# Local attention: maximum units of one query block and two heads, and the window's values as one product over 128 rows

### Which function is being tuned?

```python
# first attention: 16 heads of 8, window of 32 keys, T = 512
Q, K, V = proj(Wq, bq), proj(Wk, bk), proj(Wv, bv)
scores = einsum('bhqd,bhkd->bhqk', Q, K) / sqrt(8)
allowed = (col <= row) & (row - col < 32)
scores = where(allowed, scores, -inf)
attn = softmax(scores, axis=-1)
out = einsum('bhqk,bhkd->bhqd', attn, V)
return out @ Wo.T + bo
```

### What was edited?

A maximum unit now covers one query block and two heads of the group in place of two query blocks and one head: one mask product and one product of up to 320 columns. The reduction writes its two results to two neighbouring columns of `mxs`. The values of the 32 keys in front come from one product per block over 128 rows, with `vp` laid out block diagonal (a 128x128 matrix for each group and block, cleared once), in place of four products on 32x16 tiles. The value array's inner width `VC` goes from 16 to 32, and the arena grows from 8704 to 12288 floats a partition.

```diff
--- before.py
+++ after.py
@@ -23,7 +23,7 @@
 ST = P // HG
 QR = 3 * DH
 QROWS = HG * QR
-VC = 16
+VC = 32
 XC = D + 1
 E = 8
 WIN = 32
@@ -50,7 +50,7 @@
 NMX, NSC = 3, [2, 3]
 PTR = 8
 UB, YB, XB = 0, 4, 6
-ARENA = max(XRING * BJ * XC + 2560 + YRING * 256, 8704)
+ARENA = max(XRING * BJ * XC + 2560 + YRING * 256, 12288)
 
 
 def build(nc, x, Wq, bq, Wk, bk, Wv, bv, Wo, bo, rw0, w1, w3, w2, lnw, lnb, Wqkv, bqkv, Wproj, bproj,
@@ -170,7 +170,7 @@
         vt = view(0, NV).rearrange("p (r b h c) -> p r b h c", r=2, b=NT, h=NH)
         pT = view(NV, PTR * T).rearrange("p (r q) -> p r q", r=PTR)
         oT = view(NV + PTR * T, 2 * T).rearrange("p (r q) -> p r q", r=2)
-        vp = view(NV + (PTR + 2) * T, 2 * (NT - 1) * NH * VC).rearrange("p (r b h c) -> p r b h c", r=2, b=NT - 1, h=NH)
+        vp = view(NV + (PTR + 2) * T, 2 * (NT - 1) * NG * P).rearrange("p (r b g c) -> p r b g c", r=2, b=NT - 1, g=NG)
         XW = BJ * XC
         xb = view(0, XRING * XW).rearrange("p (r j c) -> p r j c", r=XRING, j=BJ)
         xid = view(0, XRING * XW, I32).rearrange("p (r j c) -> p r j c", r=XRING, j=BJ)
@@ -451,7 +451,7 @@
                     if n >= 2:
                         sp.wait_ge(s_pv, group(a, n - 2, NG - 1))
                     for j in range(HG):
-                        sp.dma_start(vp[ST * j:ST * (j + 1), n % 2, :, j:NH:HG], vt[P - WIN:P, n % 2, 0:NT - 1, j:NH:HG])\
+                        sp.dma_start(vp[ST * j:ST * (j + 1), n % 2, :, :, ST * j:ST * j + 16], vt[P - WIN:P, n % 2, 0:NT - 1, j:NH:HG, 0:16])\
                           .then_inc(s_vw[n % 2], 16)
 
                 for t in range(-4, SEQS):
@@ -627,13 +627,12 @@
                            start=True, stop=True).then_inc(s_ms, 1)
                         return
                     o = PS[:, MX0 + u % NMX, 0:2 * KB]
-                    mm(o, identb[:], flat(maskq[:, 2 * part:2 * part + 2]), start=True, stop=False)
-                    for i in range(2):
-                        b = 2 * part + i
-                        lo = 0 if b else WIN
-                        ins = mm(o[:, i * KB + lo:(i + 1) * KB], q3[r, m % 2, p // HG, b * P:(b + 1) * P],
-                                 strip(a, m, p)[r, b * P - WIN + lo:(b + 1) * P], start=False, stop=i == 1)
-                    ins.then_inc(s_ms, 1)
+                    g, b = p // HG, p % HG
+                    lo = 0 if b else WIN
+                    mm(o, identb[:], maskq[:, b].unsqueeze(1).broadcast_to([P, 2, KB]), start=True, stop=False)
+                    mm(o.rearrange("p (j k) -> p j k", k=KB)[:, :, lo:], q3[r, m % 2, g, b * P:(b + 1) * P],
+                       kzw[r, (m * NG + g) % KR, 2 * part:2 * part + 2, b * P - WIN + lo:(b + 1) * P],
+                       start=False, stop=True).then_inc(s_ms, 1)
 
                 def scores(s, p, part):
                     if p % HG == 0 and part == 0:
@@ -697,11 +696,8 @@
                                pT[:, (u + j) % PTR, b * P:(b + 1) * P], start=b == 0, stop=False,
                                tile_position=(0, ST * j))
                     for b in range(1, NT):
-                        for j in range(HG):
-                            o = slice(ST * j, ST * (j + 1))
-                            ins = mm(PS[ST * j:ST * j + VC, PVB, b * P:b * P + WIN], vp[o, s % 2, b - 1, g * HG + j],
-                                     pT[o, (u + HG) % PTR, (b - 1) * WIN:b * WIN], start=False, stop=b == NT - 1,
-                                     tile_position=(ST * j, ST * j))
+                        ins = mm(PS[:, PVB, b * P:b * P + WIN], vp[:, s % 2, b - 1, g],
+                                 pT[:, (u + HG) % PTR, (b - 1) * WIN:b * WIN], start=False, stop=b == NT - 1)
                     ins.then_inc(s_pv, 1)
 
                 def bias(o, k, n):
@@ -1114,6 +1110,8 @@
                 for k in range(XRING):
                     pool.wait_ge(s_ysc[k], block_done(fc, (NBLK - 1 - k) // XRING * XRING + k))
                 step(g.memset(vt[:], 0.0))
+                if not a:
+                    step(g.memset(vp[:], 0.0))
                 g.memset(vt[:, :, :, :, DH:DH + 1], 1.0).then_inc(s_one, 1)
                 for t in range(-3, SEQS + 2):
                     if t >= 0 and valid(t + 3):
@@ -1382,7 +1380,8 @@
                         vec.tensor_reduce(mxs[:, m % 2, p % NT, QROWS + col:QROWS + col + 1], PS[:, MX0 + u % NMX], AX, ALU.max)\
                            .then_inc(s_mx, 1)
                     else:
-                        vec.tensor_reduce(mxs[:, m % 2, 2 * part:2 * part + 2, QROWS + p], PS[:, MX0 + u % NMX, 0:2 * KB].rearrange(
+                        col = QROWS + p // HG * HG + 2 * part
+                        vec.tensor_reduce(mxs[:, m % 2, p % HG, col:col + 2], PS[:, MX0 + u % NMX, 0:2 * KB].rearrange(
                             "p (b k) -> p b k", k=KB), AX, ALU.max).then_inc(s_mx, 1)
 
                 def normed(s, gq):
```

### What does the profiler show before the change?

One profiled execution on the slowest core, in us unless ns is written; L12 is line 12 of the kernel. 1 busy time (PEld: TensorE's weight loads), 2 busy tenths in 40 slices (PEclk: granted clock), 3 DMA queues, 4 the chain that ended last, 5 costly groups with the idle time before them and its releaser, 6 DMA issues.

```text
span 3383.1 us, 70265 instructions
## 1 busy us (share of the span) xinstructions
PE 2572.2 (76%) x22942; PEld 1668.4 (49%) x22942; DVE 1769.2 (52%) x5530; ACT 1440.8 (43%) x3050; POOL 1636.1 (48%) x1870
## 2 busy tenths in 40 slices
PE   2229976888888768932279959998999999959991
PEld 1216654666666556622268843333333333327881
DVE  3433325666565433345522248888888888732224
ACT  1113323444444323311135526666666666634550
POOL 5765554566653345546645561534534433134551
PEclk9999997999999889955589979999999999979996
DMA  7122222222222133222122221111111101012225
GB/s 156 43 61 73 79 75 82 70 67 76 72 60 56 29 110 91 78 76 80 54 74 74 74 73 44 39 51 40 48 42 38 55 29 41 18 29 69 74 74 161
DMA packets 264270, 222.57 MB, mean 66 GB/s; under 512 B 66278, under 2 KB 244460, under 8 KB 263404
## 3 DMA queue, kind: packets, MB, share of 16 engines
q1 hardware_dynamic: 229372, 146.98, 16.4%
q0 software_dynamic: 34560, 71.11, 6.3%
HBM read 114.00 MB, written 107.53 MB: 65 GB/s over the span
## 4 chain that ended last, share of the span: by engine, by line
PE 54%; DVE 13%; another core or an unknown queue 9%; issue 8%; DMA 5%; POOL 4%; ACT 3%; SPq 3%; ACTq 0%; DVEq 0%; POOLq 0%
PE PS L498 11%; PE PS L589 11%; PE PS L502 6%; PE PS L678 6%; PE PS L626 5%; PE PS L647 5%; DVE mxs L1382 3%; POOL slot_inputs L1063 3%; ACT arena L826 2%; DMA slot_inputs<-xs,slots 2%; DVE xr L1176 2%; PE PS L696 2%; DVE mxs L1385 1%; PE PS L630 1%
## 5 line engine op out<-in xcount | busy, mean ns | idle before, releaser
L1063 POOL DMA_INDIRECT slot_inputs<-xs,slots x512 | 505.4, 987 | 909.3 <-DVE slots L1247 504.6
L920 ACT ACTIVATE arena<-PS 128x512 f32<-128x512 f32 (+1 forms) x1344 | 700.0, 587 | 401.1 <-PE PS L647 179.9
L1070 POOL DMA_INDIRECT choice_outputs<-arena x568 | 545.6, 960 | 533.1 <-DVE arena L1354 243.8
L1382 DVE TENSOR_REDUCE mxs<-PS 128x1 f32<-128x512 f32 x1024 | 651.5, 685 | 164.6 <-PE PS L626 136.1
L626 PE MATMUL PS<-w,q 96*128 96x512 f16 x1024 | 393.0, 385 | 43.9 <-DVE mxs L1382 40.0
L647 PE MATMUL PS<-q,w 100*128 100x512 f16 x1024 | 387.7, 381 | 17.9 <-ACT arena L920 17.7
L1385 DVE TENSOR_REDUCE mxs<-PS 128x2 f32<-128x320 f32 x512 | 244.9, 489 | 236.9 <-PE PS L634 122.9
L826 ACT ACTIVATE arena<-PS 128x256 f16<-128x256 f32 (+2 forms) x586 | 255.7, 448 | 256.1 <-PE PS L502 147.4
L878 ACT ACTIVATE arena<-PS,b1c 128x256 f32<-128x256 f32 x568 | 223.0, 476 | 257.0 <-PE PS L589 239.5
L1339 DVE TENSOR_TENSOR arena<-PS,arena 128x256 f16<-128x256 f32 x284 | 120.0, 422 | 404.2 <-ACT arena L826 216.1
L589 PE MATMUL PS<-W,arena 128*128 x2272 | 292.2, 282 | 6.4 <-ACT arena L878 6.0
(11 more groups left out here) (180 smaller groups left out, 3868.6 us busy)
## 6 DMA issues: line engine op xcount, KB each, us to landing
arena<-slot_inputs SPq DMA_DIRECT2D x284, 129.0 KB
G<-choice_outputs SPq DMA_DIRECT2D x128, 256.0 KB
qk_parts<-qk SPq DMA_DIRECT2D x64, 256.0 KB, 2.1
q<-qk_parts SPq DMA_DIRECT2D x128, 96.0 KB
choice_outputs<-arena POOLq DMA_INDIRECT x568
slot_inputs<-xs,slots POOLq DMA_INDIRECT x512
qk_parts<-qk SPq DMA_DIRECT2D x64, 128.0 KB, 2.0
W<-qk_parts SPq DMA_DIRECT2D x128, 48.0 KB
```

The source lines that it names most:

```text
L920: activate(pT[:, u % PTR, 0:n], PS[:, SC0 + u % NSC[a], 0:n], ACT.Exp, scale=SCALE).then_inc(s_pe, 1)
L1063: g.indirect_dma_start(Xs, bass.IndirectOffsetOnAxis(ap=slots[:, s, c, k:k + 1], axis=0), xs[:, n % XSR, k], None).then_inc(s_scat[c][n % ...
L1070: g.indirect_dma_start(Yt, bass.IndirectOffsetOnAxis(ap=xid[:, b % XRING, j, D:D + 1], axis=0), yb[:, b % YRING, j], None).then_inc(s_ysc[ ...
L1382: vec.tensor_reduce(mxs[:, m % 2, p % NT, QROWS + col:QROWS + col + 1], PS[:, MX0 + u % NMX], AX, ALU.max)\
```

### How long did it take before?

| | before |
|---|---|
| time, median of 3 | 3394.3 us (3388.91 to 3398.29) |
| profiled execution | 3384.88 us, span 3383.1 us |
| busy in the span | PE 2572.2, DVE 1769.2, ACT 1440.8, POOL 1636.1 us |
| maximum reductions of the local attention (L1385) | 512, 489 ns each |
| 800 to 1100 us: PE L630 waited for DVE L1385 | 20.8 us in 13 waits, longest 2.8 us |
| 800 to 1100 us: PE L652 waited for issue; PE L502 for ACT | 7.2 us; 5.9 us |
| granted clock of 800 to 900, 900 to 1000, 1000 to 1100 us | 0.98, 0.95, 0.98 |

### What did the forecast say?

TensorE was taken to set the pace in most of the first attention stage. The window product's 0.41 us more per group made 26 us over 64 groups, 17 us after waits, plus small clears: 3410 us, range 3388 to 3424.

### Did it help?

Slower: a run takes 1.3% more time than it did.

| | before | after |
|---|---|---|
| time, median | 3390.4 us (3385.58 to 3398.29, 10 runs) | 3435.1 us (3422.57 to 3449.24, 9 runs) |
| ratio | | 1.0127, 95% interval 1.0107 to 1.0146 |
| span of the profiled execution | 3383.1 us | 3434.6 us |
| instructions | 70265 | 66938 |
| granted clock, whole span | 0.915 | 0.903 |

A forecast was written before the change was run, and what follows sets the result against it.

The forecast's parts named there:

- The price of the new product: First attention stage, window product on TensorE: 0.41 us more per group, 26 us over 64 groups.
- The two terms of the prediction, 0.80 and 0.39 us: Window product per group on TensorE: 0.80 us for six new float32 records, 0.39 us for the twelve small products before.
- What the maxima give: Maximum units on TensorE: dropping one weight load and one product from each of 512 units saves almost nothing.
- The rival of the prediction: TensorE paced by instruction supply or loads: 512 dropped pairs save 36 us, about 3375 us; chance of over 0.3% faster 0.10.
- I let a third vanish in those waits: First attention stage: TensorE's waits for VectorE hide a third of the 26 us added, leaving 17 us.
- The larger clears on GpSimd: Clearing the larger arrays on GpSimd: adds a few us at most, mostly behind the first gathers.

### Why was the prediction wrong?

The prediction was 3410 us, within 3388 to 3424, mostly for slower. The kernel became slower, by 44.7 us, and 3435.1 us lies above the range.

**The main cause.** The three full-array float32 products for the values of the 32 keys in front hold TensorE for 0.69 us per group of four heads, where twelve products on four tiles side by side held it for 0.29 us. In 64 groups that is 25.6 us on the engine that sets the pace of the stage, and the longer stage then ran more of its time at the half clock level. With this half of the change alone the kernel was 49.4 us slower; with the whole change but the product put back on four tiles it was level (ratio 1.0008, 0.9992 to 1.0024).

**The price of the new product: right at the full clock level only.** It was worked out from the router's logits, which have the same float32 loads: 0.133 us a record, six records, 0.41 us more per group, 26 us in all. The trace after shows 0.69 us for six records, 0.115 us each, and 0.40 us more than the 0.29 us of the twelve small ones. The two terms of the prediction, 0.80 and 0.39 us, were busy times with the end of the last record in them, each 0.1 us above the time from start to start; in their difference this drops out. Over both clock levels the busy time of a group grew by more, from 0.39 to 1.01 us. The mean record lasts 310 ns, and it would have been wrong to multiply that; starts, not durations, give the price. The Trainium skill, in "TensorE: Matmul & The Clock Gate", section "LDWEIGHTS (loading the stationary operand)", puts a load at its number of columns divided by 1.2, in ns, whatever the number of rows; for 128 columns that is an estimate of 107 ns, and the trace agrees at the full clock level, with 115 ns from one float32 record to the next; at the half level the six records took 1.31 us, 218 ns each. With both operands read as bfloat16 the same three products took 0.09 us and the kernel was 20.4 us faster than before; by the Trainium skill, same page, section "Weight-path perf modes — Fast Weight Load (FWL) and DoubleRow", a full load of 128 columns that is not float32 goes faster, and the 0.03 us a record of this run is in line with it, though the run changed the passes together with the loads and does not tell them apart.

**What the maxima give: right in the trace, slightly off in time.** The prediction said that one product of 320 columns in place of two of 160 saves almost nothing, since the pair already streams by its columns. A unit took 0.28 us before and after. Alone, the new units made the kernel 6.6 us faster (ratio 0.9976, 0.9963 to 0.9989), which the prediction had at zero; what they come from no run shows. The rival of the prediction, 0.07 us saved for each of 512 dropped pairs, 36 us in all, is refuted by the same run.

**The step that failed: "I let a third vanish in those waits".** The sum took 26 us of added work on TensorE and discounted it to 17 us, since TensorE waits for VectorE part of the time. Waits did shrink, by about the 9 us that were said: TensorE's idle time in the stage fell by 12.1 us. But its busy time grew by 53.1 us, not by 26 us. The other 27.5 us are mostly work at a lower clock, which had no term in the sum: the granted clock of the stage fell from 0.97 to 0.92. By an estimate from these two means some 103 us of the stage ran at the half level in place of 36 us, and at the full level half of that time would have been enough: the clock took 52 us in place of 18, 34 us more, a rough match. Part of this is the new product itself, and part is work that the change left alone: the mask product of 512 columns lasted 400 ns on average in place of 384 ns. A mask product that takes 0.14 us at 2.4 GHz took 0.27 us at 1.2 GHz behind the pauses, a window product 1.31 us in place of 0.69 us. The rows for this were in the trace before: after the pause of 2.82 us at 914.82 us, the block product took 1.83 us in place of 1.00 us. The prediction had the clock of the stage as given. The Trainium skill says in the same page, section "What's actually happening", that TensorE is slowed unless activity lifts it; the trace agrees in part, with slow products behind seven of the ten pauses of 2.8 us in the stage before and none behind the other three.

**Time on TensorE cost more than itself.** With the small products repeated against zeros, so that they held TensorE for 0.52 us and 0.72 us in place of 0.29 us, the kernel was 21.9 and 40.2 us slower than before. The added time at the full clock is 64 times 0.23 us, 14.7 us, and 64 times 0.43 us, 27.5 us: the loss is 1.5 times as much. For the change itself, 44.7 us, it is 1.7 times. So the time of the product accounts for most of the loss, whatever its kind. The full change lost 4.5 us more than the tripled small products, which is within the intervals of both (36 to 50 us and 32 to 45 us). Its granted clock over 600 to 1100 us was the lower one, 0.91 against 0.95, on another chip; a share of the kind of product in the clock is not excluded.

**The other terms.** The larger clears on GpSimd (3.51 and 2.66 us, in place of one of 1.80 us) were said to lie mostly behind the first gathers; the last clear ends at 512.3 us, and the next step there starts at 513.48 us, once VectorE's variance is done. From the last scatter of the layer in front to that step it is 10.2 us before and after, so they cost nothing. The value loads of 32 columns take 110 ns (median) in place of 97 ns for 16. Layout, loads and clears together came to about 5 us, which is no more than the intervals of the two runs that it is the difference of.

**What stays open.** In every sequence VectorE and ScalarE both stand still for some microseconds (up to 4.9), though the maxima and scores they wait for appear finished, and the profile names no releaser it knows. These pauses were there before. Why a pause of 1.8 us was followed by the half level in the kernel with the tripled products, while the clock of the kernel with the new maxima alone was 1.00 over the stage with pauses of the same length, wasn't found. The kernel before was profiled on one chip only, and there it was 27 us slower than on a second one; whether its clock in this stage was higher on the second is not known. The float32 load and the float32 passes weren't tried apart.

### What carries over to other kernels?

Price a small product by its load and its number of records, from a row with the same load, and not by its columns: four tiles side by side hid the loads that one full-array float32 product showed, so fewer instructions took more than twice the time. Where an engine sets the pace and its clock has two levels, count what the pauses do to the clock before discounting added work against them; here each added microsecond at full clock cost 1.5 to 1.7. If a block-diagonal product can be in a 16-bit type, with the coarser values that this gives, it is the better form: 0.09 us against 0.29 us.

### What did the runs show of the hardware?

- A float32 product is two records, each with its own load; with 128x128 weights and 32 columns to stream, the records follow each other at 0.115 us at the full clock level and at 0.218 us at the half level (1.31 us for six), in bfloat16 at 0.03 us (0.09 us for three).
- Float32 products on four diagonal tiles of 32x16 follow each other at 12 ns a record (24 in 0.29 us), and 24 more add only 0.23 us.
- The clock behind a pause depends on more than the pause's length: before the change seven of ten pauses of 2.8 us were followed by a half-level stretch, the one at 914.82 us by one of about 4 us, and three by none; after it, the pause of 2.51 us was followed by about 6 us at the half level.
